# First expert products from three products of rounded halves, the halves made on GpSimd, and the queues written in another order

## Chip, cores, metric

The kernel runs on one Trainium2 chip, on all 8 of its cores. Each core computes two of the sixteen sequences; the cores don't exchange anything. The metric is the device time of the slowest core, in microseconds (us); below, times of single operations are in ns where they say so.

## What is computed

Two layers. In each, the tokens are normalised and go through an attention and through a mixture of experts, whose results are added to the tokens. Each core holds 2 sequences of 256 tokens of width 128.

```python
x  = hidden_states                      # per core: 2 sequences x 256 tokens x 128
xn = layernorm(x)
x  = x + attention0(xn) + mixture0(xn)  # 16 heads of 8, relative positions; x1 = xn + n + n @ mix_w
xn = layernorm(x)
x  = x + attention1(xn) + (attention2(xn), then mixture1)

# a mixture, for the tokens n of one sequence; 8 experts, the two best of each token count
probs = softmax(n @ router_w)
gates = probs where the expert is one of the token's best two, else 0
for e in range(8):
    h   = act(n @ w1[e] + b1[e])        # 128 -> 512; silu in layer 0, gelu in layer 1
    out = out + gates[e] * (h @ w2[e] + b2[e])   # 512 -> 128
```

There are four mixtures on a core: 0 and 1 (layer 0, one for each sequence) and 2 and 3 (layer 1). All 8 experts are computed for all tokens. The first product of an expert, n @ w1[e], is what the change is about.

## The kernel before

There is no scheduler at run time: the table ORDER holds for each engine the sequence of its steps by name, and each engine walks through its own. Semaphores hold the engines together, so a step that waits holds up everything behind it on its engine. The steps that matter here:

- **up.i** on TensorE (function `up`, products at line 1064) is half of an expert's first product: two products of a 128x128 piece of w1 with the 256 tokens, `hidT`, in float32. i runs over 64: 16 for each mixture, so up.0 to up.15 is mixture 0, and so on. Until up.43 its result goes to one PSUM bank, `up_bank`, so up.i waits until ScalarE has read up.i-1. From up.44 it rotates through four banks of `score`.
- **hidden.i**, **tanh.i** on ScalarE (lines 567, 569, 575) and **silu.i** on VectorE (line 1389) make the activation `hT` of it; in layer 1 it is hidden.i alone (Gelu). Changes between Exp and Gelu reload ScalarE's table (line 579).
- **down.i** on TensorE (line 1083) is the second product, for half of the tokens; **add** on VectorE (line 1410) weighs it by the gate.
- **scores**, **subtract**, **values** on TensorE (lines 902 to 915, 956, 975) are layer 0's attention: `partial_max` on VectorE (lines 1270 and 1277) finds maxima, **shift.k** on GpSimd (line 750) spreads them for subtract.k, exp.k follows on ScalarE (line 592). **mask.s** on GpSimd (line 740) makes the masked queries that scores take. **root** on GpSimd (line 714) is the root that each normalisation waits for, in the order in which VectorE asks.
- **most**, **score** on TensorE (lines 1016, 1030) are layer 1's attentions. SyncE brings their operands: **put.a**, **copies.a** (six DMAs) and **maxima.a**.
- **turn_hid.f** transposes a mixture's normalised tokens, **take_hid.f** on ScalarE writes them to `hidT`, from which **logits.f** and the ups start.

Both layers' w1 (`w1`, 2 x 8 experts x 512 columns of float32 for each of the 128 partitions) and w2 are loaded at the start by SyncE, in pieces of four experts (1 MB each), w1 before w2, layer 0 before layer 1; TensorE waits at the first and the fifth expert of a layer for the piece.

Some operands are "float32r" (`f32r`): values rounded on writing, which TensorE multiplies in one pass instead of several. The scores (`ks`, `qm`) are made so before the change already, with the rest that the rounding leaves held in other rows of the same tile.

## Time and profile before

| | us |
|---|---|
| median of 3 runs | 284.73 (284.15 to 285.58) |
| the profiled execution, its own time | 284.13 |
| its slowest core's span (core 0) | 282.3 |
| spans of the 8 cores | 278.3 to 282.3 |
| TensorE busy (share of the span) | 253.6 (90%) |
| VectorE busy | 192.9 (68%) |
| ScalarE busy | 158.1 (56%) |
| GpSimd busy | 61.2 (22%) |

The profile is of one execution, on its slowest core. PE is TensorE's matmuls, PEld its weight loads, DVE VectorE, ACT ScalarE, POOL GpSimd, SP SyncE; a "q" behind a name is the engine's queue of issued instructions. One product of float32 operands leaves two matmul records, one of float32r operands one record: the 128 products of the 64 ups are 256 records. The length of a matmul record includes its way through the array and overlaps the next one; what one costs in a dense row is the distance from start to start.

### The profile page before, as it was taken

The page shows a single profiled execution, that of the slowest core. Times are in us where ns is not written, and L with a number is a line of the kernel's source. Part 1 is how long each engine was busy: PE and PEld are TensorE (multiplying, and loading weights), DVE is VectorE, ACT ScalarE, POOL GpSimd, SP SyncE. Part 2 cuts the span into 40 slices and gives each one's busy share as a digit, 9 for nine tenths or more (in the row PEclk, how much of TensorE's full clock was granted, in tenths as well). Part 3 has the DMA queues.
Part 4 walks back from the last instruction along what each step waited for, and adds up shares of the span by engine and source line. Part 5 has one row for each costly group of instructions (what it writes and reads, how often), then busy time and mean ns, then how long its engine had stood idle before and what let it go on. Part 6 is the DMA issues. An engine that isn't in the chain of part 4 may idle for free.

```text
span 282.3 us, 6203 instructions; the slowest of 8 cores (278.3 to 282.3 us)
## 1 busy us (share of the span) xinstructions
PE 253.6 (90%) x2344; PEld 214.0 (76%) x2344; DVE 192.9 (68%) x474; ACT 158.1 (56%) x309; POOL 61.2 (22%) x70
## 2 busy tenths in 40 slices
PE   0849599899999999999999999879999999999991
PEld 0639478689799978877888777556878767899891
DVE  3688879878787888989899863684688314434324
ACT  2500356673543554668364889782435799992350
POOL 6682323112362553241000020400000003000000
PEclk9977799999999999999999999985999999999998
DMA  6999990000000000131300001540000000000000
GB/s 150 265 308 226 296 277 19 3 0 2 2 2 0 2 0 2 77 113 63 117 11 19 2 19 77 183 120 0 1 20 1 21 2 2 0 2 19 3 0 19
DMA packets 13516, 17.27 MB, mean 61 GB/s; under 512 B 2016, under 2 KB 8560, under 8 KB 13488
## 3 DMA queue, kind: packets, MB, share of 16 engines
q1 hardware_dynamic: 12688, 16.50, 20.0%
q10 hardware_dynamic: 800, 0.39, 0.6%
q8 instruction: 19, 0.31, 0.4%
q14 instruction: 9, 0.07, 0.1%
HBM read 14.00 MB, written 2.36 MB: 58 GB/s over the span
## 4 chain that ended last, share of the span: by engine, by line
PE 70%; DVE 15%; ACT 6%; issue 5%; POOL 1%; DMA 1%; DVEq 1%; ACTq 0%; POOLq 0%
PE up_bank L1064 14%; PE value_bank L1083 9%; PE down_bank L1083 9%; PE score L1064 6%; PE score L915 5%; PE small L847 4%; PE score L1016 3%; PE value_bank L982 3%; PE score L902 2%; PE score L956 2%; PE value_bank L975 2%; DVE hT L1389 2%; PE score L1030 2%; PE small L839 2%; DVE pm L1270 2%
## 5 line engine op out<-in xcount | busy, mean ns | idle before, releaser
L592 ACT ACTIVATE probs<-score 128x1024 f32<-128x1024 f32 x48 | 47.6, 1024 | 12.1 <-PE score L956 8.7
L1064 PE MATMUL up_bank<-hidT,w 128*128 128x256 f32 x176 | 50.1, 409 | 2.4 <-ACT hT L569 2.0
L1310 DVE TENSOR_REDUCE most<-score 128x4 f32<-128x1024 f32 x32 | 38.1, 1221 | 4.0 <-PE score L1016 2.7
L714 POOL TENSOR_TENSOR rstd<-ve,half 128x2 f32<-128x2 f32 x12 | 8.5, 710 | 148.0 <-DVE ve L1210 147.9
L567 ACT ACTIVATE half_up<-up_bank,half_b 128x256 f32<-128x256 f32 x64 | 26.8, 472 | 22.0 <-PE up_bank L1064 21.8
L1064 PEld LDWEIGHTS up_bank<-hidT,w 128*128 128x128 f32 x176 | 31.7, 199 | 8.7 <-ACT hT L569 2.8
L1083 PE MATMUL value_bank<-w,hT 128*128 128x128 f32 x256 | 33.1, 276 | 1.2 <-DVE hT L1389 1.2
L1083 PE MATMUL down_bank<-w,hT 128*128 128x128 f32 x256 | 33.3, 279 | 0.0
L1083 PEld LDWEIGHTS value_bank<-w,hT 128*128 128x128 f32 x256 | 31.2, 192 | 2.4 <-DVE hT L1389 1.6
L1083 PEld LDWEIGHTS down_bank<-w,hT 128*128 128x128 f32 x256 | 31.7, 195 | 1.5 <-issue 0.4
L1389 DVE SCALAR_TENSOR_TENSOR hT<-tanh_up,half_up 128x512 f32<-128x512 f32 x32 | 26.1, 822 | 4.2 <-ACT tanh_up L575 3.0
L750 POOL TENSOR_TENSOR shift<-nm,const 16x512 fp32r<-16x512 f32 x16 | 17.0, 1061 | 48.3 <-DVE nm L1283 48.1
L1270 DVE TRANSPOSE_TENSOR_REDUCE pm<-score 128x16 f32<-128x512 f32 x32 | 22.6, 710 | 3.3 <-PE score L915 2.0
L915 PE MATMUL score<-qx,toep 128*128 128x128 f32 x168 | 23.9, 285 | 0.0
L915 PEld LDWEIGHTS score<-qx,toep 128*128 128x128 f32 x168 | 22.1, 202 | 0.0
L575 ACT ACTIVATE tanh_up<-half_up 128x512 f32<-128x512 f32 x32 | 20.2, 631 | 1.0
L569 ACT ACTIVATE hT<-score,b 128x256 f32<-128x256 f32 x40 | 15.7, 479 | 7.0 <-PE score L1064 6.8
L569 ACT ACTIVATE hT<-up_bank,b 128x256 f32<-128x256 f32 x24 | 10.0, 468 | 17.1 <-PE up_bank L1064 17.1
L1064 PE MATMUL score<-hidT,w 128*128 128x256 f32 x80 | 18.9, 382 | 0.0
L740 POOL TENSOR_TENSOR qm<-qs,const 128x1024 fp32r<-128x1024 f32 x8 | 15.6, 1947 | 11.3 <-PE score L915 11.0
L982 PE MATMUL value_bank<-probs,vz 128*32 128x128 f32 x512 | 17.3, 275 | 0.4 <-DVEq L1413 0.3
L902 PE MATMUL score<-qm,ks 128*128 128x256 f32 x64 | 16.5, 342 | 0.0
(170 smaller groups left out, 396.5 us busy)
## 6 DMA issues: line engine op xcount, KB each, us to landing
w<-in_L_ffn_w SPq DMA_DIRECT2D x2, 1024.0 KB, 10.7
w<-in_L_ffn_We SPq DMA_DIRECT2D x2, 1024.0 KB, 10.5
by_head<-halves SPq DMA_DIRECT2D x4, 512.0 KB, 3.4
ks<-by_head SPq DMA_DIRECT2D x12, 128.0 KB, 3.1
qs<-by_head SPq DMA_DIRECT2D x12, 128.0 KB, 2.9
qs<-mostT SPq DMA_DIRECT2D x4, 128.0 KB, 2.6
rows<-in_rows SPq DMA_DIRECT2D x1, 448.0 KB, 4.4
rows<-in_rows SPq DMA_DIRECT2D x1, 320.0 KB, 5.3
```

Of the source, the lines that this page charges most:

```text
L567: last = act.activation(half_up[:, i % 2, ft % 2, :], src, ACT.Identity, scale=0.5, bias=half_b1[:, at])
L569: last = act.activation(hT[:, e % HIDDEN, ft, :], src, ACT.Gelu, bias=b1[:, 1, at])
L575: act.activation(tanh_up[:, i % 2, :, :], half_up[:, i % 2, :, :], ACT.Tanh).then_inc(tanh_done.sem, 1)
L592: act.activation(probs[:, x % KEPT, :], src[:, :], ACT.Exp, scale=SCALE).then_inc(probs_ready.sem, 1)
L902: last = pe.matmul(view[:, group * GH:(group + 1) * GH, :], ks[:, att % 2, PAIR * heads + group, kb * P:(kb + 1) * P], qm[:, s % 2, group, ...
L915: last = pe.matmul(view[:, :, m * RHO:(m + 1) * RHO], toep[:, at:at + P], qx[:, s // T % 2, :, l0:l0 + RHO], start=False, stop=True, skip_ ...
L982: last = pe.matmul(values_out[GD * n:GD * (n + 1), 0:P], vz[:, att % 2, kb, u, PAIR * (z % G) + e, :], p[:, at:at + P], start=u == kb == 0 ...
L1064: last = pe.matmul(hidden_bank(i)[:, (ft % 2) * L:(ft % 2 + 1) * L], w1[:, layer_of(f), e, ft * P:(ft + 1) * P], hidT[:, f % B, :], start= ...
L1083: last = pe.matmul(down_out[place][:, t * D:(t + 1) * D], hT[:, e % HIDDEN, ft, t * P:(t + 1) * P], w2[:, layer_of(f), e, ft, :], start=ft ...
L1270: last = v.tensor_reduce(pm[:, k % 2, kb * 16:(kb + 1) * 16], score_of(("scores", k))[:, kb * UH * U:(kb + 1) * UH * U].rearrange("p (b c) ...
L1310: v.tensor_reduce(most[:, att % 2, :, PAIR * jp:PAIR * jp + PAIR, g].rearrange("p t e -> p e t"), score_of(("most", m)).rearrange("p (e t ...
L1389: v.scalar_tensor_tensor(hT[:, e % HIDDEN, 2 * pair:2 * pair + 2, :], tanh_up[:, i % 2, :, :], 1.0, half_up[:, i % 2, :, :], ALU.add, ALU. ...
```

## The change

The first product becomes three. w1 is split into `w1_high` (w1 rounded to float32r) and `w1_low` (the rest), the tokens into two parts of `hid_parts` in the same way, and up.i makes high x high, high x low and low x high into the same place in PSUM: six float32r products instead of two float32 ones. It waits for each expert's split.

```diff
-        w1 = sb("w1", [P, 2, E, F])
+        w1_at = nc.sbuf_base
+        w1_raw = sb("w1_raw", [P, E, F])
+        w1_low = nc.alloc_sbuf_tensor_at("w1_low", [P, E, F], f32r, offset=w1_at)
+        w1_high = sb("w1_high", [P, E, F], f32r)
+        hid_parts = sb("hid_parts", [P, B, 2, L], f32r)
...
             for half in range(2):
-                for which in range(2):
-                    load_experts(sp, 1, which, half)
+                load_experts(sp, 1, 1, half)
...
+            def load_up(k):
+                e = slice(2 * k, 2 * k + 2)
+                sp.wait_ge(up_done.sem, up_done.at(1, 2 * (2 * k + 2)))
+                load(sp, up_loaded[1][k], w1_raw[:, e, :], a["L1_ffn_We1"][e].rearrange("e p f -> p e f"))
...
+            def split_w1(i):
+                n, e = divmod(i, E)
+                if n == 0:
+                    if e % EARLY == 0:
+                        pool.wait_ge(up_loaded[0][e // EARLY], counts[up_loaded[0][e // EARLY]])
+                else:
+                    pool.wait_ge(up_done.sem, up_done.at(1, 2 * (e + 1)))
+                    if e % 2 == 0:
+                        pool.wait_ge(up_loaded[1][e // 2], counts[up_loaded[1][e // 2]])
+                raw, high = w1_raw[:, e, :], w1_high[:, e, :]
+                pool.tensor_copy(high, raw).then_inc(w1_rounded.sem, 1)
+                pool.wait_ge(w1_rounded.sem, w1_rounded.at(n, e + 1))
+                pool.tensor_tensor(w1_low[:, e, :], raw, high.bitcast(f32), ALU.subtract).then_inc(w1_split.sem, 1)
+                pool.wait_ge(w1_split.sem, w1_split.at(n, e + 1))
...
             def fill(count, bank):
                 for _ in range(count):
-                    pe.matmul(bank, ones[:, :], ones[:, :], start=True, stop=True)
+                    pe.matmul(bank, ones[:, :], shift[:, 1, :, :].rearrange("p a b -> p (a b)"), start=True, stop=True)
...
             def up(i):
-                if e % EARLY == 0 and pair == 0:
-                    loaded = up_loaded[layer_of(f)][e // EARLY]
-                    pe.wait_ge(loaded, counts[loaded])
+                if pair == 0:
+                    pe.wait_ge(w1_split.sem, w1_split.at(layer_of(f), e + 1))
                 if e == 0 and pair == 0:
-                    pe.wait_ge(hidT_out.sem, hidT_out.at(f, 1))
+                    pe.wait_ge(hid_split.sem, hid_split.at(f, 1))
...
                 for ft in (2 * pair, 2 * pair + 1):
-                    last = pe.matmul(hidden_bank(i)[:, (ft % 2) * L:(ft % 2 + 1) * L], w1[:, layer_of(f), e, ft * P:(ft + 1) * P],
-                                     hidT[:, f % B, :], start=True, stop=True)
+                    for n, (w_part, h_part) in enumerate(((w1_high, 0), (w1_high, 1), (w1_low, 0))):
+                        last = pe.matmul(hidden_bank(i)[:, (ft % 2) * L:(ft % 2 + 1) * L], w_part[:, e, ft * P:(ft + 1) * P],
+                                         hid_parts[:, f % B, h_part, :], start=n == 0, stop=n == 2)
...
+            def split_hid(f):
+                v.wait_ge(hidT_out.sem, hidT_out.at(f, 1))
+                if f >= B:
+                    v.wait_ge(up_done.sem, up_done.at(f - B, 2 * E))
+                v.tensor_copy(hid_parts[:, f % B, 0, :], hidT[:, f % B, :]).then_inc(hid_high.sem, 1)
+                v.wait_ge(hid_high.sem, hid_high.at(f, 1))
+                v.tensor_tensor(hid_parts[:, f % B, 1, :], hidT[:, f % B, :], hid_parts[:, f % B, 0, :].bitcast(f32),
+                                ALU.subtract).then_inc(hid_split.sem, 1)
```

`w1_low` lies over `w1_raw`, so a split is made in place, and there is room for one layer's w1 at a time. Layer 1's comes in four pieces of two experts (512 KB) that SyncE issues once mixture 1's ups have read the places: load_up.0 after up.19, load_up.1 after up.23, load_up.2 after up.27, load_up.3 after up.31. ORDER is new in every engine. On SyncE its start:

```diff
-        put.2 copies.2 put.3 copies.3 maxima.2 maxima.3 put.4 copies.4 put.5 copies.5 maxima.4 maxima.5 store.0 store.1
+        load_up.0 put.2 copies.2 put.3 load_up.1 copies.3 load_up.2 maxima.2 load_up.3 maxima.3 put.4 copies.4 put.5
+        copies.5 maxima.4 maxima.5 store.0 store.1
```

TensorE also gets "fill" steps, products whose results nobody reads: ten and two of 512 columns around the first transpose (they take ones and the zeroed `shift`), and 2, 4, 2 and 2 of 128 columns with `eye` between up.32 and up.34.

On TensorE, around mixture 0's first up, there stood before (L839 turns the normalised tokens, L847 with `rw` is the router's product, L855 a projection of the second sequence):

```order
L839 MATMUL small<-eye,n 128x128 x2
L956 MATMUL score<-shift,ones 128x512 x2
L847 MATMUL small<-rw,hidT 128x8 x2
L1064 MATMUL up_bank<-hidT,w 128x256 x2
L949 MATMUL down_bank<-eye,pm 16x128
L855 MATMUL small<-xT,wk 128x256 x2
L902 MATMUL score<-qm,ks 128x256 x2
L909 MATMUL score<-qm,far_keys 128x256 x2
L1064 MATMUL up_bank<-hidT,w 128x256 x2
```

and now (L876 is the turn, L884 the router, L986 turn_max, L1101 the up):

```order
L876 MATMUL small<-eye,n 128x128 x2
L884 MATMUL small<-rw,hidT 128x8 x2
L986 MATMUL down_bank<-eye,pm 16x128
L1101 MATMUL up_bank<-hid_parts,w_high 128x256 x2
L1101 MATMUL up_bank<-hid_parts,w_low 128x256
L1101 MATMUL up_bank<-hid_parts,w_high 128x256 x2
L1101 MATMUL up_bank<-hid_parts,w_low 128x256
L993 MATMUL score<-shift,ones 128x512 x2
```

up.0 now stands ahead of the first subtract, and the second sequence's transposes and projections, part of which came before it, follow after up.7.

On GpSimd, between mask.1 and shift.2, there stood before:

```order
L740 TENSOR_TENSOR qm<-qs,const 128x1024 x2
L818 TENSOR_SCALAR half_b<-b 128x32
L714 TENSOR_TENSOR rstd<-ve,half 128x2
L770 MEMSET vz 128x2048
L774 MEMSET vz 128x4x8 x2
L714 TENSOR_TENSOR rstd<-ve,half 128x2
L750 TENSOR_TENSOR shift<-nm,const 16x512
L740 TENSOR_TENSOR qm<-qs,const 128x1024
L714 TENSOR_TENSOR rstd<-ve,half 128x2
L750 TENSOR_TENSOR shift<-nm,const 16x512 x2
```

and now, behind mask.1 and the first three splits (of the five splits behind shift.1 the first and the last are shown):

```order
L775 TENSOR_TENSOR qm<-qs,const 128x1024
L785 TENSOR_TENSOR shift<-nm,const 16x512 x2
L755 CAST w_high<-w_raw 128x512
L757 TENSOR_TENSOR w_low<-w_raw,w_high 128x512
...
L755 CAST w_high<-w_raw 128x512
L757 TENSOR_TENSOR w_low<-w_raw,w_high 128x512
L775 TENSOR_TENSOR qm<-qs,const 128x1024
L733 TENSOR_TENSOR rstd<-ve,half 128x2
L785 TENSOR_TENSOR shift<-nm,const 16x512
```

Five splits now stand ahead of mask.3, of the second sequence's first root (L733) and of shift.2.

On GpSimd, around layer 1's splits, now (split 8 stands behind shift.12):

```order
L785 TENSOR_TENSOR shift<-nm,const 16x512 x2
L755 CAST w_high<-w_raw 128x512
L757 TENSOR_TENSOR w_low<-w_raw,w_high 128x512
L785 TENSOR_TENSOR shift<-nm,const 16x512
L755 CAST w_high<-w_raw 128x512
L757 TENSOR_TENSOR w_low<-w_raw,w_high 128x512
L785 TENSOR_TENSOR shift<-nm,const 16x512
L795 CAST ks<-const 128x1024
L800 MEMSET qs 128x1024
L785 TENSOR_TENSOR shift<-nm,const 16x512
```

Behind the last of these rows come splits 10 to 15 and then the root of layer 1's second sequence (root.7), which before followed that shift directly.

## Rows read from the trace of the kernel before

**Rows 1.** The cores: span, and TensorE's mean granted clock.
```profile
core 0: 282.3 us, clock 0.961
...
core 6: 278.3 us, clock 0.979
```

**Rows 2.** Stages: busy PE, PEld, DVE, ACT, POOL (instructions), clock, DMA share, GB/s.
```profile
0.00:35.00 35.00, 20.16 (x90) 17.23 (x91) 25.03 (x67) 9.06 (x19) 19.81 (x31) 0.85 0.90 249
60.00:165.00 105.00, 103.51 (x954) 89.22 (x952) 89.22 (x183) 58.29 (x113) 27.69 (x24) 1.00 0.09 28
165.00:184.00 19.00, 17.61 (x310) 12.70 (x309) 10.83 (x44) 16.57 (x26) 4.86 (x6) 1.00 0.31 105
184.00:220.00 36.00, 33.72 (x230) 27.12 (x227) 25.64 (x46) 18.05 (x41) 0.00 (x0) 0.86 0.10 27
220.00:237.00 17.00, 16.16 (x306) 11.90 (x304) 4.99 (x22) 14.98 (x22) 0.70 (x1) 1.00 0.05 11
237.00:276.00 39.00, 38.60 (x288) 35.41 (x288) 13.51 (x56) 24.72 (x58) 2.15 (x3) 1.00 0.02 4
```

**Rows 3.** The chain of work in order of time: start, length, line, records.
```profile
56.68 0.89 PE score L915 x8
...
268.03 3.46 PE score L1064 x16
271.48 1.78 PE down_bank L1083 x16
```

**Rows 4.** TensorE's groups by form: records, busy us, mean ns; idle before.
```profile
L1064 PE MATMUL up_bank<-hidT,w 128*128 128x256 f32 x176 | 50.1, 409 | 2.4 <-ACT hT L569 2.0 <-ACT half_up L567 0.3
...
L1064 PE MATMUL score<-hidT,w 128*128 128x256 f32 x80 | 18.9, 382 | 0.0
```

**Rows 5.** TensorE's timeline, two float32r pairs and what follows: start, length.
```profile
84.32 0.39 PE L902 MATMUL score<-qm,ks 128*128 128x256 f32 x2
84.55 0.40 PE L909 MATMUL score<-qm,far_keys 128*128 128x256 f32 x2
84.79 0.38 PE L994 MATMUL down_bank<-eye,pv 128*128 128x128 f32 x2
```

**Rows 6.** GpSimd's groups by form: count, busy us, mean ns; idle before.
```profile
L750 POOL TENSOR_TENSOR shift<-nm,const 16x512 fp32r<-16x512 f32 x16 | 17.0, 1061 | 48.3 <-DVE nm L1283 48.1
L740 POOL TENSOR_TENSOR qm<-qs,const 128x1024 fp32r<-128x1024 f32 x8 | 15.6, 1947 | 11.3 <-PE score L915 11.0
...
L801 POOL CAST spread<-spread_once 64x512 fp32r<-64x512 f32 x1 | 0.6, 608 | 1.6 <-DMA spread_once<-in_spread 1.6
```

**Rows 7.** VectorE's timeline: the same step (L1277) twice.
```profile
96.63 0.17 DVE L1277 TENSOR_TENSOR pm<-pm 128x16 f32<-128x16 f32 x1
...
104.87 1.00 DVE L1277 TENSOR_TENSOR pm<-pm 128x16 f32<-128x16 f32 x1
```

**Rows 8.** GpSimd's timeline around the second of them.
```profile
103.79 2.05 POOL L740 TENSOR_TENSOR qm<-qs,const 128x1024 fp32r<-128x1024 f32 x1 [1.50 <-PE score L915]
```

**Rows 9.** VectorE's silu step, the source view of line 1389: ns min/median/max.
```profile
L1389 DVE SCALAR_TENSOR_TENSOR hT<-tanh_up,half_up x32: 647/693/2383, 42.9 to 162.1; 128x512 f32<-128x512 f32 x32
```

**Rows 10.** VectorE's groups: the two steps that GpSimd stretches most.
```profile
L1389 DVE SCALAR_TENSOR_TENSOR hT<-tanh_up,half_up 128x512 f32<-128x512 f32 x32 | 26.1, 822 | 4.2 <-ACT tanh_up L575 3.0 <-DVE res L1410 0.5 <-DVE qx L1244 0.5
...
L1277 DVE TENSOR_TENSOR pm<-pm 128x16 f32<-128x16 f32 x16 | 6.8, 424 | 0.5
```

**Rows 11.** DMA issues: count, KB each, median us from issue to landing.
```profile
w<-in_L_ffn_We SPq DMA_DIRECT2D x2, 1024.0 KB, 10.5
by_head<-halves SPq DMA_DIRECT2D x4, 512.0 KB, 3.4
```

**Rows 12.** TensorE's timeline: the first up.
```profile
38.76 1.11 PE L1064 MATMUL up_bank<-hidT,w 128*128 128x256 f32 x4
```

**Rows 13.** ScalarE's groups: table loads, Gelu into the four banks.
```profile
L569 ACT ACTIVATE hT<-score,b 128x256 f32<-128x256 f32 x40 | 15.7, 479 | 7.0 <-PE score L1064 6.8
L579 ACT ACT_TABLE_LOAD x10 | 12.8, 1283 | 4.1 <-issue 3.9
```

More of the change, by code:

```diff
@@ L94 @@
-        subtract.7 scores.17 turn_values.2 down.10 spread.14 down.11 turn_max.8 scores.18 values.3 spread.15 subtract.8
-        scores.19 turn_values.3 turn_n1.1 up.13 scores.20 up.14 turn_max.9 turn_ao.0 scores.21 mix.1 down.12 down.13
-        subtract.9 o.0 turn_max.10 up.15 values.4 scores.22 subtract.10 scores.23 down.14 down.15 turn_hid.1 turn_max.11
-        scores.24 logits.1 scores.25 subtract.11 up.16 turn_x.2 turn_values.4 scores.26 turn_max.12 up.17 scores.27 qk.2
-        subtract.12 up.18 turn_max.13 values.5 scores.28 scores.29 v.2 turn_values.5 subtract.13 v.3 up.19 values.6
@@ L114 @@
-        values.23 up.50 up.51 up.52 up.53 down.46 down.47 down.48 up.54 up.55 down.49 up.56 down.50 down.51 down.52
-        down.53 down.54 down.55 up.57 up.58 turn_values.22 up.59 down.56 down.57 down.58 down.59 turn_values.23
-        turn_gates.3 up.60 up.61 up.62 up.63 down.60 down.61 down.62 b2.3 down.63 turn_ao.5 o.5
+        fill.10 turn_x.0 fill.2 k.0 turn_n1.0 k.1 q.0 mix.0 q.1 v.0 spread.0 spread.1 spread.2 spread.3 spread.4
+        scores.0 scores.1 scores.2 spread.5 scores.3 turn_max.0 turn_hid.0 logits.0 turn_max.1 up.0 subtract.0 spread.6
@@ new lines @@
+        spread.12 down.10 turn_values.2 scores.16 subtract.7 scores.17 spread.13 up.14 scores.18 turn_max.8 spread.14
+        up.15 scores.19 down.11 down.12 down.13 spread.15 subtract.8 values.3 turn_max.9 mix.1 scores.20 turn_values.3
+        subtract.9 scores.21 turn_ao.0 values.4 scores.22 o.0 turn_max.10 scores.23 turn_values.4 turn_hid.1 down.14
+        down.15 up.16 turn_max.11 subtract.10 logits.1 up.17 scores.24 scores.25 subtract.11 up.18 turn_x.2 turn_max.12
+        values.5 qk.2 turn_values.5 up.19 subtract.12 scores.26 scores.27 qk.3 scores.28 turn_max.13 scores.29 up.20
@@ new lines @@
+        score.4 score.5 turn_values.8 values.9 score.6 score.7 values.10 turn_values.9 turn_x.3 score.8 score.9
+        values.11 turn_values.10 qk.4 score.10 score.11 turn_values.11 values.12 turn_ao.2 score.12 score.13 o.2
+        turn_values.12 values.13 qk.5 values.14 score.14 score.15 turn_values.13 turn_hid.2 turn_values.14 fill.2
+        logits.2 up.32 values.15 most.16 most.17 v.4 up.33 turn_values.15 fill.4 v.5 fill.2 turn_ao.3 fill.2 up.34 o.3
+        most.18 most.19 up.35 down.32 down.33 up.36 most.20 most.21 down.34 up.37 down.35 most.22 most.23 up.38 down.36
@@ L166 @@
+        var_x1.3 divide.20 norm_x1.3 divide.21 split_hid.3 divide.22 take_logits.3 add.22 router.3 add.23 compare.3
+        divide.23 choose.3 var_acc.2 norm_acc.2 add.24 add.25 add.26 add_b2.3 add.27 add.28 add.29 add.30 add.31
+        var_acc.3 add_o.5 norm_acc.3
     """,
     "gpsimd": """
-        root.0 copy_wk.0 spread_copy.0 root.1 far.0 gain_n1.0 mask.0 mask.1 half_b1.0 root.2 place.0 root.3 shift.0
-        mask.2 root.4 shift.1 shift.2 mask.3 shift.3 shift.4 mask.4 shift.5 shift.6 clear.2 mask.5 shift.7 shift.8
@@ L170 @@
[L170 to L171 removed]
+        root.0 copy_wk.0 root.1 far.0 gain_n1.0 place.0 spread_copy.0 mask.0 root.2 half_b1.0 mask.1 split_w1.0
+        split_w1.1 split_w1.2 mask.2 shift.0 shift.1 split_w1.3 split_w1.4 split_w1.5 split_w1.6 split_w1.7 mask.3
+        root.3 shift.2 root.4 shift.3 shift.4 mask.4 gain_n1.1 shift.5 shift.6 mask.5 clear.2 shift.7 shift.8 mask.6
@@ L172 @@
+        shift.9 root.5 shift.10 mask.7 root.6 shift.11 shift.12 split_w1.8 shift.13 split_w1.9 shift.14 clear.3 shift.15
+        split_w1.10 split_w1.11 split_w1.12 split_w1.13 split_w1.14 split_w1.15 root.7 clear.4 root.8 clear.5 gain_hid.2
+        root.9 gain_hid.3 root.10 root.11
     """,
@@ L497, in _ @@
             for what, i in work("sync"):
-                if what == "put":
+                if what == "load_up":
+                    load_up(i)
+                elif what == "put":
                     put(i)
@@ L1087, in _ @@
             pe.wait_ge(ones_ready, 1)
+            pe.wait_ge(shift_ready, 1)
             begun = set()
@@ L1508, in _ @@
                     silu(i)
+                elif what == "split_hid":
+                    split_hid(i)
                 elif what == "low":
```

150 lines of the change are left out of this document (76 added, 74 removed).

## The prediction

> **What bounds the kernel now.** I read the cores first: the slowest has 282.3 us, the fastest 278.3 [rows 1]; the run's time lies 1.8 us above the span. Then busy time by stage [rows 2]. From 60 to 165 us (layer 0's attentions and mixtures, the start of layer 1's) TensorE is busy 103.5 of 105 us, with VectorE's 89.2 beside it. From 165 to 184 and from 220 to 237 us (layer 1's scores) ScalarE has 16.6 of 19 and 15.0 of 17 us: the exponentials set the pace, 16 of them in the second stretch, about 1 us each, and almost no up is in there. From 184 to 220 TensorE has 33.7 of 36 us, from 237 to 276 38.6 of 39. Before 35 us it has only 20.2, at a mean clock of 0.85: it waits for short chains. So work taken off TensorE counts in layer 0 (32 ups), in 184 to 220 us (up.32 to up.43) and at the end (up.44 to up.63), as far as VectorE and ScalarE allow.
>
> **The products: what they save.** Sixteen records of float32 products take 3.46 us in a dense row [rows 3]: 216 ns a record, four records to an up, 0.865 us. The 176 and 80 records of the two groups [rows 4] are 256, or 64 ups. The trace has float32r products of the same 256 columns: two start at 84.32, the next two at 84.55, what follows at 84.79 [rows 5], so 115 to 120 ns each; I take 118. Their weight loads of 128 columns are inside that distance. Six of them are 0.71 us; an up saves 0.155 us, 64 ups 9.9 us (at 115 ns 11.2, at 120 ns 9.3). By stage: layer 0 5.0 us, 184 to 220 us 1.9, the end 3.1.
>
> **What of it stays in layer 0.** GpSimd gets 16 splits. One is a cast of 128x512, which for 64x512 took 0.61 us, and a two-operand step of 512 columns, for which there is 1.06 us (16x512) and half of 1.95 (128x1024), 0.97 [rows 6]; with the gaps 1.7 us, 27 us in all, all before the end of layer 0's mixtures. GpSimd has room for it, but VectorE pays. A step of 0.17 us took 1.00 us [rows 7] when it fell beside GpSimd's mask, 103.79 to 105.84 us [rows 8]; it ended with it. The silu step has a median of 693 ns and a maximum of 2383 [rows 9], with a mean of 822, so 32 x 129 ns = 4.1 us lost, and line 1277 another 16 x (424 - 174) = 4.0 [rows 10]. [...]
>
> These 8 us of stretching lie beside GpSimd's masks (15.6 us), shifts (17.0) [rows 6] and some 12 us of other steps: 0.18 us for each us of GpSimd. 27 us more make 4.9 us more on VectorE; bounds 0 (the splits fall beside steps that read PSUM) and 8 us (0.3 per us). The two split_hid steps of layer 0 add 2 x (0.35 + 0.35) = 1.4 us, by half of silu's 0.69, which is twice as wide. VectorE was at 85% from 60 to 165 us: with 5 us less on TensorE and 6 us more on VectorE both are bounds at once. I let this cost 3 us of the 5.0 (0 to 6).
>
> **Waits behind the splits.** GpSimd's row is strict, so three places count.
> (a) Five splits stand ahead of mask.3, the second sequence's root and shift.2: 5 x 1.7 + 1.95 + 0.7 + 0.7 (the normalisation) = 11.9 us from shift.1 to turn_x.1. For this time TensorE has the rows from subtract.1 to turn_x.1: six ups (4.3 us), four downs of eight records at 111 ns (3.6) and four scores, three with eight records of line 915 (0.89 us) and two float32r products, one with four of these (together 3.9) [rows 3]: 11.8 us and some small products. It just holds, cost 0; six silus of 0.69 us in GpSimd's way would make it 3 (0 to 3).
> (b) Split 8 waits for load_up.0, issued after up.19, and shift.13 stands behind it. 512 KB landed in 3.4 us, 1 MB among other loads in 10.5 [rows 11]; I take 4, then 1.7 + 1.06, so 6.8 us, against 5.5 us that TensorE has between up.19 and subtract.13. Cost 1.3 (0 to 2.5).
> (c) load_up.3 is issued after up.31; then splits 14 and 15, root.7 and norm_x.3: 4 + 3.4 + 0.7 + 0.7 = 8.8 us until turn_x.3. In between TensorE has four downs (3.6 us) and six scores, each of which waits for an exponential of 1 us: over 8.8 with three rows of values. Cost 0 (0 to 1.5).
> copies.3 behind load_up.1 has over 10 us until most.8 and costs nothing. The sum is 1.3 us (0 to 7); I count 1.5. Layer 1's w1 gone from the first loads frees 2 MB of DMA that nobody waits for: nothing.
>
> **The order at the start.** Before, the first up comes at 38.76 us [rows 12], behind the second sequence's projections. Now the first sequence's tokens go first: turn_hid.0, take_hid.0, split_hid.0, and up.0 can start near 29 us; of the split weights the first are there by about 23 us (mask.1 at 21 us, one split). Mixture 0 fills TensorE where it waited. But VectorE is at 25.0 of 35 us there [rows 2], so I count 2 us (a gain of 6 to a loss of 2). The ten fills of 512 columns, at half clock 427 ns each, are over before the first transpose at 6.7 us. [...] Core 6 ran at 0.979 instead of 0.961 and was 4.0 us faster [rows 1]. I take 1 us (0 to 4).
>
> **Layer 1.** From 184 to 220 us the 12 ups save 1.9 us; split_hid.2 adds 0.7 us ahead of up.32, beside logits.2, and the single `up_bank` waits for ScalarE, whose share is unchanged: 1.4 us stays. At the end 20 ups save 3.1 us. ScalarE's Gelus come at 15.7 / 40 x 2 = 0.79 us an up [rows 13] against now 0.71 for the product, so bursts of ups wait for ScalarE; but its order has two table loads of 1.28 us fewer there (router_exp.3 and top_exp.3 stand together), which covers the burst. 3.1 us stays, with 1.5 and 4.5 as bounds.
>
> **The sum.** From 284.1 us, the profiled time: -5.0 + 3.0 (layer 0's products, VectorE) + 1.5 (waits) - 2.0 (start) - 1.0 (clock) - 1.4 - 3.1 (layer 1) = -8.0, so 276.1 us. The median of the runs lies 0.6 us above the profiled run: 276.7; I say 276.5.
>
> **Rivals.**
> *More of it arrives, 271.5.* The start gains 5, the clock 2, VectorE costs 2, the waits (a) to (c) nothing, layer 1 as above: -5.0 + 2 - 5 - 2 - 4.5 = -14.5, so 269.6 at most and 270.2 as a median; with the start at 4 and the clock at 1.5, about 271.5. For it: TensorE's 15 idle us in the first 35. Against it: VectorE has 25 us of work in them.
> *VectorE is the bound of layer 0, 283.* The 5.0 us are given back and one more, the waits cost 2, the start and the clock nothing: -5.0 + 6.0 + 2.0 - 4.5 = -1.5, with the 0.6 of the median 283.2. For it: the stretched steps [rows 7 to 10] and 89.2 us of VectorE's work in 105. Against it: it is idle for 16 of them, and a stretch hurts only where TensorE waits for that step.
> *GpSimd's row is the bound, slower, 289.* One mechanism: the splits ahead of mask.3, shift.13 and root.7 reach TensorE in all three places, 7 us; the stretched VectorE takes back the 5.0 us, and with the second sequence late the start loses 2: -5.0 + 5.0 + 7 + 2 - 4.5 = +4.5. It decides when (a) needs clearly more than 12 us, that is from 1.8 us a split on. For it: TensorE's cover in (a) is equal to the need. Against it: GpSimd was idle for 221 of 282 us.
> *The new products don't run at 118 ns.* The trace has them only in pairs. At 144 ns each an up would be 0.865 us again and nothing saved: 276.5 + 9.9 = 286.4. The pairs have other weights for each product, which speaks against it; it is part of the slower case.
>
> **How the numbers follow.** The forecast, 276.5 (273 to 281), has 0.50. More arrives (below 273): 0.17. VectorE's bound, 281 to 285.5: 0.18, of which half lies below 283.3. GpSimd's row or dear products: 0.15. A measurement of this kernel can tell 0.5%, 1.4 us, from no change: faster is below 283.3 us, 0.50 + 0.17 + 0.09 = 0.76; within it 0.09; slower, above 286.1, 0.15. The range for 8 in 10 leaves out the lower part of the second case (below 270, 0.08) and the upper part of the last (above 288, 0.10).
>
> **What would show it.** Up rows: start to start 118 ns, six to an up, 0.71 us. GpSimd busy 61 + 27 = 88 us. Silu's mean up from 822 to about 950 ns, its median as before. The first up near 29 us. TensorE's waits ahead of turn_x.1, subtract.13 and turn_x.3: about 1 us each or nothing; over 3 us each would be the slower case. The end stage 3 us shorter with two table loads fewer. I am wrong where an up is not near 0.71 us, or where the share of GpSimd's time that VectorE pays is far from 0.18.

## The result, and the profile after

The changed kernel takes 289.65 us (median of 4 runs, 288.41 to 291.12) against 284.56 for the kernel before in the same job: 1.0152 times the time, interval 1.0107 to 1.0197. It is slower by 4 to 5 us (1.5% by the ratio, 5.1 us by the medians), where 276.5 was forecast. In some of the jobs below single executions were disturbed; the ratios leave these out, and so they count, not the medians.

The profiled run had 291.12 us. Its cores (answer to [rows 1]), fastest and slowest:

```profile
core 2: 282.2 us, clock 0.970
...
core 4: 288.5 us, clock 0.962
```

The page of core 4: busy time, and the chain that ended last.

```profile
PE 253.8 (88%) x2504; PEld 220.5 (76%) x2504; DVE 205.8 (71%) x482; ACT 154.4 (54%) x305; POOL 94.0 (33%) x102
...
PE 55%; DVE 32%; issue 6%; DMA 3%; POOL 1%; ACT 1%; SPq 1%; DVEq 1%; POOLq 0%; ACTq 0%
```

The chain of the kernel before:

```profile
PE 70%; DVE 15%; ACT 6%; issue 5%; POOL 1%; DMA 1%; DVEq 1%; ACTq 0%; POOLq 0%
```

TensorE is as busy as before (253.6), although its ups got cheaper; VectorE has 12.9 us more, GpSimd 33. A third of the chain is VectorE's now, where it was 15%. By stage (columns as in [rows 2]):

```profile
0.00:35.00 35.00, 24.60 (x106) 19.47 (x107) 24.09 (x60) 8.57 (x19) 27.15 (x39) 0.85 0.87 214
35.00:60.00 25.00, 20.48 (x167) 18.94 (x167) 20.59 (x44) 13.55 (x29) 14.18 (x13) 0.86 0.19 53
60.00:165.00 105.00, 95.81 (x905) 85.03 (x904) 90.91 (x183) 53.79 (x107) 40.43 (x36) 1.00 0.15 43
...
237.00:276.00 39.00, 38.81 (x464) 35.56 (x457) 16.27 (x66) 28.82 (x62) 2.88 (x4) 1.00 0.02 5
276.00:289.00 13.00, 6.93 (x60) 6.54 (x58) 4.50 (x16) 2.01 (x6) 0.69 (x1) 0.93 0.04 10
```

TensorE is now idle for 9 us between 60 and 165 us, where it was idle for 1.5, and for 4.5 between 35 and 60. The groups of GpSimd and VectorE that carry the forecast's terms:

```profile
L757 POOL TENSOR_TENSOR w_low<-w_raw,w_high 128x512 fp32r<-128x512 f32 x16 | 21.0, 1310 | 1.3
...
L755 POOL CAST w_high<-w_raw 128x512 fp32r<-128x512 f32 x16 | 10.8, 677 | 31.1 <-DMA w_raw<-in_L_ffn_We 30.3
...
L1442 DVE SCALAR_TENSOR_TENSOR hT<-tanh_up,half_up 128x512 f32<-128x512 f32 x32 | 26.3, 831 | 2.4 <-ACT tanh_up L592 1.4 <-DVE res L1463 0.3 <-DVE vp L1267 0.2
...
L1435 DVE TENSOR_TENSOR hid_parts<-hidT,hid_parts 128x256 fp32r<-128x256 f32 x4 | 3.3, 830 | 0.1
```

A split is 1.99 us, some 2.1 with its gaps, where 1.7 was forecast. The silu's mean hardly rose (822 to 831 ns; 950 forecast). Most of the stretch is in other steps. VectorE's timeline on core 4 from 35 to 44 us, mixture 0's router (start, length):

```profile
35.46 0.17 DVE L1390 RECIPROCAL red<-red 128x2 f32<-128x2 f32 x1
35.66 1.19 DVE L1391 TENSOR_TENSOR prob<-prob,red 128x16 f32<-128x16 f32 x1
...
38.18 1.31 DVE L1403 TENSOR_TENSOR cmp<-prob 128x64 f32<-128x64 f32 x1
...
40.27 1.31 DVE L1242 TENSOR_TENSOR cmp<-cmp 128x128 f32<-128x128 f32 x1
...
43.52 0.17 DVE L1417 TENSOR_TENSOR gate<-prob,sel 128x16 f32<-128x16 f32 x1
```

GpSimd beside it, splits 4 to 6, and then TensorE, from its first up on:

```profile
35.54 1.28 POOL L757 TENSOR_TENSOR w_low<-w_raw,w_high 128x512 fp32r<-128x512 f32 x1
...
38.12 1.28 POOL L757 TENSOR_TENSOR w_low<-w_raw,w_high 128x512 fp32r<-128x512 f32 x1
...
40.18 1.26 POOL L757 TENSOR_TENSOR w_low<-w_raw,w_high 128x512 fp32r<-128x512 f32 x1
```

```profile
31.48 0.77 PE L1101 MATMUL up_bank<-hid_parts,w_high 128*128 128x256 f32 x2 [1.07 <-DVE hid_parts L1435]
...
43.75 0.38 PE L876 MATMUL small<-eye,gate 128*8 128x128 f32 x2 [2.55 <-DVE gate L1417]
46.10 2.04 PE L1120 MATMUL down_bank<-w,hT 128*128 128x128 f32 x8 [1.97 <-issue]
```

The 1.07 us ahead of the first up are for split_hid.0, whose second step is stretched too:

```profile
30.23 1.15 DVE L1435 TENSOR_TENSOR hid_parts<-hidT,hid_parts 128x256 fp32r<-128x256 f32 x1
```

Each stretched step of the router ends as the split's second step beside it ends: 36.85 and 36.82, 39.49 and 39.40, 41.58 and 41.44 us. TensorE then waits twice, at 43.75 and 46.10 us, 4.5 us in all, and its granted clock for the 25 us is 0.86. The first wait is for the gates. The second ends when silu.1 does: down.0 needs it, and it took 1.63 us (44.37 to 46.00) instead of 0.69, beside mask.3. Here it is with the silu after it, and the mask:

```profile
44.37 2.23 DVE L1442 SCALAR_TENSOR_TENSOR hT<-tanh_up,half_up 128x512 f32<-128x512 f32 x2
```

```profile
43.53 1.92 POOL L775 TENSOR_TENSOR qm<-qs,const 128x1024 fp32r<-128x1024 f32 x1
```

For the experiments I also use the median over the eight cores of the time at which a step starts. It comes from one profiled execution of each kernel and so has no interval:

```
                          silu.31  exp.31  exp.32  exp.47    end
before                      163.1   182.5   216.1   234.2  280.4
e3 (old order, products)    162.2   181.7   215.4   233.5  278.0
e2 (new order, old prod.)   159.9   180.1   215.7   232.7  278.3
e1 (new order, products)    161.1   181.1   216.5   233.5  276.1
after                       170.6   190.9   226.1   243.1  285.7
```

silu.31 ends layer 0, exp.31 to exp.32 holds ups 32 to 43, exp.47 to the end holds ups 44 to 63.

### The profile page after: what moved, and what is told of

It is laid out like the page before. It is cut to its first block, busy times and chain, and to the rows that moved or that the text cites. A ratio compares the mean times of both kernels' runs of the same rounds, so it can differ in the third digit from the quotient of the medians.

```text
span 288.5 us, 6601 instructions; the slowest of 8 cores (282.2 to 288.5 us)
## 1 busy us (share of the span) xinstructions
PE 253.8 (88%) x2504; PEld 220.5 (76%) x2504; DVE 205.8 (71%) x482; ACT 154.4 (54%) x305; POOL 94.0 (33%) x102
## 4 chain that ended last, share of the span: by engine, by line
PE 55%; DVE 32%; issue 6%; DMA 3%; POOL 1%; ACT 1%; SPq 1%; DVEq 1%; POOLq 0%; ACTq 0%
PE down_bank L1120 10%; PE value_bank L1120 8%; PE up_bank L1101 7%; PE score L1101 5%; DVE hT L1442 4%; PE value_bank L1019 4%; DVE pm L1312 4%; PE small L884 3%; PE score L1067 3%; DMA toep<-in_toep 3%; PE score L1053 3%; DVE most L1352 2%; PE value_bank L1012 2%; PE score L952 2%; DVE qx L1286 2%
## 5 line engine op out<-in xcount | busy, mean ns | idle before, releaser
L584 ACT ACTIVATE half_up<-up_bank,half_b 128x256 f32<-128x256 f32 x64 | 26.8, 472 | 38.3 <-PE up_bank L1101 25.7
L733 POOL TENSOR_TENSOR rstd<-ve,half 128x2 f32<-128x2 f32 x12 | 9.2, 766 | 102.0 <-DVE ve L1252 101.9
L1101 PE MATMUL up_bank<-hid_parts,w_high 128*128 128x256 f32 x176 | 38.0, 309 | 2.6 <-issue 1.3
L1101 PEld LDWEIGHTS up_bank<-hid_parts,w_high 128*128 128x128 f32 x176 | 28.5, 198 | 5.9 <-issue 3.5
L785 POOL TENSOR_TENSOR shift<-nm,const 16x512 fp32r<-16x512 f32 x16 | 17.6, 1100 | 46.2 <-DVE nm L1325 45.8
L1120 PEld LDWEIGHTS value_bank<-w,hT 128*128 128x128 f32 x256 | 30.6, 192 | 0.8
L1101 PE MATMUL up_bank<-hid_parts,w_low 128*128 128x256 f32 x88 | 25.4, 289 | 0.0
L757 POOL TENSOR_TENSOR w_low<-w_raw,w_high 128x512 fp32r<-128x512 f32 x16 | 21.0, 1310 | 1.3
L755 POOL CAST w_high<-w_raw 128x512 fp32r<-128x512 f32 x16 | 10.8, 677 | 31.1 <-DMA w_raw<-in_L_ffn_We 30.3
L1019 PE MATMUL value_bank<-probs,vz 128*32 128x128 f32 x512 | 18.1, 285 | 0.4 <-DVEq L1466 0.2
L586 ACT ACTIVATE hT<-score,b 128x256 f32<-128x256 f32 x40 | 15.2, 496 | 6.2 <-PE score L1101 6.0
```

The lines of the kernel that those rows point to most:

```text
L584: last = act.activation(half_up[:, i % 2, ft % 2, :], src, ACT.Identity, scale=0.5, bias=half_b1[:, at])
L586: last = act.activation(hT[:, e % HIDDEN, ft, :], src, ACT.Gelu, bias=b1[:, 1, at])
L757: pool.tensor_tensor(w1_low[:, e, :], raw, high.bitcast(f32), ALU.subtract).then_inc(w1_split.sem, 1)
L1019: last = pe.matmul(values_out[GD * n:GD * (n + 1), 0:P], vz[:, att % 2, kb, u, PAIR * (z % G) + e, :], p[:, at:at + P], start=u == kb == 0 ...
L1101: last = pe.matmul(hidden_bank(i)[:, (ft % 2) * L:(ft % 2 + 1) * L], w_part[:, e, ft * P:(ft + 1) * P], hid_parts[:, f % B, h_part, :], st ...
L1120: last = pe.matmul(down_out[place][:, t * D:(t + 1) * D], hT[:, e % HIDDEN, ft, t * P:(t + 1) * P], w2[:, layer_of(f), e, ft, :], start=ft ...
```

## Experiments

Theory A: the splits on GpSimd cost VectorE, and through it TensorE, more than the products save. Theory B: the order, the fills or the late loads cost it. Ratios are to the kernel before, with 95% intervals. "Core medians" are times as in the table above; not all have a row there.

**Parts alone.** e1 keeps only expert 0's split, whose weights all ups read; e2 has the changed order with the old products; e3 the old order with three float32r products, from one expert's split of 128 columns.

```diff
-... mask.1 split_w1.0 split_w1.1 split_w1.2 mask.2 ... (e1)
+... mask.1 split_w1.0 mask.2 ...
-for n, (w_part, h_part) in enumerate(((w1_high, 0), (w1_high, 1), (w1_low, 0))): ... (e2)
+last = pe.matmul(..., w1_raw[:, e, ft * P:(ft + 1) * P], hidT[:, f % B, :], start=True, stop=True)
-last = pe.matmul(..., w1[:, layer_of(f), e, ...], hidT[:, f % B, :], start=True, stop=True) (e3)
+for n, (w_part, h_part) in enumerate(((w1_high, 0), (w1_high, 1), (w1_low, 0))):
+    last = pe.matmul(..., w_part[:, 0, :], hid_parts[:, 0, h_part, :], start=n == 0, stop=n == 2)
```

> The changed kernel without its splits on GpSimd but for the first expert's: all ups multiply that one expert's split weights (so the expert results are not the reference's), everything else as in the changed kernel (order, loads, split_hid, fills, three products). Theory A, the splits on GpSimd are the cause (they stretch VectorE's steps and stand ahead of masks, shifts and roots): 15 x 2.1 us of GpSimd work gone, the time falls from 289.7 to 277 to 280 us, and the router's chain of VectorE steps after up.0 is back at 0.2 us a step. Theory B, the new order of TensorE and VectorE is itself dearer: 287 to 290 us.

> The changed kernel's order, fills and loads with the old products: two float32 products an up from the loaded weights, no splits on GpSimd or VectorE. Theory A: the order by itself is worth about nothing, 283 to 287 us, and the distance to the run with one split is what the products save, 7 to 9 us. Theory B: 292 us or more, since the order loses and the dearer products come on top.

> The kernel before, in its old order, with three float32r products an up and split_hid, from a 128-column piece of one expert's weights that GpSimd splits once (so the expert results are not the reference's); hid_parts has one place instead of two. It shows what the cheaper products are worth where nothing else changes. Theory A: 9.9 us less on TensorE of which 7 to 8 arrive, 276 to 278 us. If VectorE is already the bound of layer 0, only layer 1's share arrives: 280 to 282 us.

Measured: e1 281.11 us, 0.988 (0.9835 to 0.9924); e2 282.93, 0.9955 (0.9925 to 0.9986); e3 282.93, 0.9944 (0.9906 to 0.9983). The fifteen splits cost 8.5 us (289.65 - 281.11; 7.7 by the ratios, 9.6 by core medians); B falls. The products together with their split_hid are worth 1.8 us in either order, not 6.5. The products without split_hid were not run.

**The fills.** e4 is the changed kernel without them.

```diff
-fill.10 turn_x.0 fill.2 k.0 ... fill.2 logits.2 ... fill.4 v.5 fill.2 turn_ao.3 fill.2
+turn_x.0 k.0 ... logits.2 ... v.5 turn_ao.3
```

> The changed kernel without its fill products. Theory A, fills only hold the clock: 289.5 to 292 us, with a lower granted clock before 35 us. A rival, the fills themselves delay the first transposes and the rows around up.32 (ten plus two at the start end with the first transpose): 286 to 288 us.

287.88 us, 1.0143 (1.0091 to 1.0195): the interval overlaps the changed kernel's. No gain and no cost of the fills can be told: the medians differ by 1.8 us, the core medians by 1.2, the ratios by 0.1%. Nor do they show in the clock: the median of the cores' granted clocks is 0.85 from 0 to 35 us and 0.95 from 184 to 220 us, in both kernels.

**Queue, wait or hold-off.** All three on e1: e6 has two memsets for each split, e10 real splits into a place that nobody reads, e11 three casts.

```diff
+pool.memset(blanks[:, 0:640], 0.0); pool.memset(blanks[:, 0:1400], 0.0)                 (e6)
+pool.tensor_copy(free_high, w1_raw[:, e, :]); pool.tensor_tensor(free_low, ..., ALU.subtract)  (e10)
+for n in range(3): pool.tensor_copy(free_high[:, n, :], w1_raw[:, e, :])                (e11)
```

> As e1_one_split (281.1), with two memsets of 640 and 1400 columns (about 0.6 and 1.3 us, they write SBUF and read nothing) in the place of each split but expert 0's, with the same waits. Nobody waits for them. Memsets keep GpSimd's row as late as the splits did, but read no SBUF. If the 8.5 us are the queue's (steps behind the splits come late), the time is 288 to 290. If they come from VectorE being held off by steps that read SBUF, it is 281 to 283. In between, the parts can be read off.

> As e6_blanks (281.1), but the memsets are real splits again: the same cast and the same step of two operands, which read the loaded weights and write a place of their own that nobody reads or waits for. If the 8.5 us come from VectorE held off by GpSimd's reading, the time is that of the changed kernel, 288 to 290. If they come from TensorE waiting for the split weights, it is 281 to 282.5.

> As e10_unwaited_splits, but each split is three casts of 512 columns (0.61 us each, 1.9 us together, one input from SBUF) in the place of a cast and a step of two operands. If any GpSimd step that reads SBUF holds VectorE off, the time is as with real splits, 287 to 290. If only steps with two inputs do, as far as the casts' own 0.61 us go it is 281 to 283.

Measured: e6 0.9866 (0.9811 to 0.992), 281.09 us; e10 1.0174 (1.0111 to 1.0237); e11 1.0062 (1.0008 to 1.0116). Ends by core medians: 277.6, 286.3, 281.6. e6's two memsets take 0.63 and 1.27 us, and their rows in the trace show no input (`MEMSET blanks<-`); all thirty take 28.5 us, e10's thirty steps, which read SBUF (`w_raw`), 29.7 (medians of the cores). As long a row on GpSimd costs nothing in time; the same row with reading costs 8.7 us, though nobody waits for a split in e10. e11's 45 casts, 0.61 us each and 30.2 to 30.7 us in all, cost 4.0. VectorE's busy time rises with it, by 8.1 us from e6 to e10 (200.0 to 208.1, medians of the cores). In e6 and e10, core 4, the same router step and its neighbour:

```profile
35.22 0.17 DVE L1414 TENSOR_TENSOR prob<-prob,red 128x16 f32<-128x16 f32 x1
...
37.02 0.29 DVE L1265 TENSOR_TENSOR cmp<-cmp 128x128 f32<-128x128 f32 x1
```

```profile
34.86 1.18 DVE L1415 TENSOR_TENSOR prob<-prob,red 128x16 f32<-128x16 f32 x1
...
39.47 1.32 DVE L1266 TENSOR_TENSOR cmp<-cmp 128x128 f32<-128x128 f32 x1
```

And the window from 35 to 60 us, e6 and then e10 (core 4):

```profile
35.00:60.00 25.00, 24.41 (x217) 22.59 (x216) 23.32 (x58) 16.93 (x35) 14.54 (x13) 1.00 0.22 59
```

```profile
35.00:60.00 25.00, 20.86 (x166) 19.12 (x166) 20.47 (x43) 13.38 (x28) 13.46 (x12) 0.86 0.07 22
```

The gates come 3.7 us later (gate at 39.02 in e6, 42.72 in e10), TensorE waits for them and then for silu.1, as above, and its mean clock falls from 1.00 to 0.86. The clock in the traces is either 1.00 or 0.50, and a record of the old up's products starts 216 ns after the last one at 1.00 and 427 ns at 0.50 (kernel before). So 0.86 is 7 of 25 us at half clock, 3.5 us of work at the most. exp.4 is 6.2 us later by core medians (63.9 and 70.1), more than the gates. How much of that is the clock's, the cores of the changed kernel show: from the gates to exp.4 the four with 0.86 take 27.3 to 27.8 us, the one with 1.00 takes 25.7; in e10 four with 0.86 take 27.5 to 27.7, one with 0.96 takes 25.8. So the clock costs some 2 us there.

**Place.** The complete changed kernel with layer 0's splits elsewhere on GpSimd:

```diff
-shift.1 split_w1.3 split_w1.4 split_w1.5 split_w1.6 split_w1.7 mask.3 root.3 shift.2 root.4 shift.3
+shift.1 split_w1.3 mask.3 root.3 split_w1.4 ... split_w1.7 shift.2 root.4 shift.3                     (e5)
+shift.1 split_w1.3 mask.3 root.3 shift.2 root.4 shift.3 split_w1.4 split_w1.5 ... shift.5 split_w1.6 split_w1.7  (e9)
+shift.1 split_w1.3 mask.3 root.3 split_w1.4 shift.2 root.4 shift.3 split_w1.5 ... shift.5 split_w1.6 split_w1.7  (e15)
```

> The changed kernel with splits 4 to 7 moved behind mask.3 and the root on GpSimd (split 3 stays ahead of them); every step is still there. Theory A1 (layer 0's splits cost because the small VectorE steps of the router and of the second sequence stand beside them, 35 to 46 us): mask.3 waits for TensorE's scores.4 anyway, so the splits move into the 9.6 us in which GpSimd sat idle before shift.2 (46.6 to 56.2 us) and some 3 to 5 of the 8.5 us that the splits cost come back: 284.5 to 287. Theory A2 (any 20 us of splits in the first 60 us cost the same, wherever they stand, since VectorE is short of time throughout): 289 to 290. Theory A3 (the price is the queue, mask.3 and the root coming late): 283 to 285.

> The changed kernel, complete, with splits 4 and 5 behind shift.3 and splits 6 and 7 behind shift.5 on GpSimd; split 3 stays behind shift.1. In e5_mask_first the splits had been put ahead of shift.2, and the chain of waits ran through GpSimd there (mask, root, four splits, shift: 14 us in a row); in the changed kernel it ran through VectorE's router steps (34.4 to 43.7 us, against 34.0 to 39.2 us beside the memsets of e6_blanks). In the new places GpSimd is idle for 5.9 and 7.7 us in e1_one_split, and no chain of small VectorE steps is beside them. If the price is one of place (what stands beside or behind the splits), 4 to 7 of the 7 us of layer 0's first 60 us come back: 282.5 to 286. If each us of a step that reads SBUF costs the same wherever it stands, 288 to 290.

> The changed kernel, complete, with split 3 behind shift.1, split 4 between the root behind mask.3 and shift.2, split 5 behind shift.3, splits 6 and 7 behind shift.5: each in a gap of GpSimd's row and ahead of the up that reads it. If place is what the price hangs on: 3 to 6 us of layer 0's 6.3 come back, 283.5 to 286.5. If the price is paid wherever the splits stand: 288.5 to 290.

Measured: e5 1.0218 (1.0168 to 1.0267), e9 1.0157 (1.0096 to 1.0218), e15 1.0046 (1.0004 to 1.0088). I missed twice. In e5 the chain of waits (start, length) goes through GpSimd itself, from the mask to shift.2:

```profile
43.54 1.06 POOL rstd L733
44.59 0.05 issue
44.65 0.62 POOL w_high L755
...
45.34 1.61 POOL w_low L757
...
47.69 1.78 POOL w_low L757
...
52.87 1.27 POOL w_low L757
...
54.21 1.38 POOL shift L785
55.59 0.04 issue
55.63 0.73 PE score L993 x2
```

The four splits there take 9.5 us, not some 8.1 as in the changed kernel, since GpSimd's steps are held up too: both `w_low` steps of 1.6 and 1.8 us, for 1.3, fell beside silus. In e9 split 4 comes too late for up.8:

```profile
53.68 1.27 POOL w_low L757
54.95 0.04 issue
55.00 1.65 PE up_bank L1101 x6
```

e15 has every split in a gap and ahead of its up: 4.1 us come back by core medians (end 281.6 for 285.7), 3.0 by the ratios, whose intervals don't overlap. Place matters, but only one of the three new places gained by it.

**Which engine is the pace.** e8 is e3 with one product for three; e13 and e14 are the kernel before, with half of each silu, and with memsets for masks.

```diff
-for n, (w_part, h_part) in enumerate(((w1_high, 0), (w1_high, 1), (w1_low, 0))):   (e8)
+for n, (w_part, h_part) in enumerate(((w1_high, 0),)):
-v.scalar_tensor_tensor(hT[:, e % HIDDEN, 2 * pair:2 * pair + 2, :], tanh_up[:, i % 2, :, :], ...)  (e13)
+v.scalar_tensor_tensor(hT[:, e % HIDDEN, 2 * pair, :], tanh_up[:, i % 2, 0, :], ...)
-pool.tensor_tensor(qm[:, s % 2, :, :, :], qs[...], const[...], ALU.mult)            (e14)
+pool.memset(qm[:, s % 2, :, :, :].bitcast(f32), 1.0); pool.memset(qm[:, s % 2, :, :, :].bitcast(f32), 0.0)
```

> As e3_old_order_products (282.9: the order before, rounded operands), but one float32r product in the place of three, so an up is two products of 118 ns, 0.24 us in place of 0.71; the result leaves the two small parts out. It takes 30 us more off TensorE, 15 of them in layer 0. If TensorE is the bound of layer 0 and the end, as the forecast had it, 256 to 262. If layer 0 goes by VectorE and ScalarE, and the end by ScalarE's Gelus, the saved time hardly arrives: 274 to 280.

> The kernel before, with each silu over one half of its columns (the other half of hT stays as it was set at the start, so the result is another): some 0.35 us less on VectorE for each of 32 silus, 11 us in layer 0, none off TensorE. If VectorE is the pace of layer 0, as e8_one_product leads me to think, 4 to 8 us come off: 277 to 281. If TensorE is the pace, as the forecast had it, no more than 1 us: 283.5 to 285.

> The kernel before, with two memsets of 1024 columns (0.95 us each) in the place of each of the eight masks (1.9 us, it reads SBUF with two inputs); the masked queries are zero, so the result is another. GpSimd's row stays as long, but 15.6 us of reading are gone from it. By e10 against e6, 31 us of split steps cost 8.6 us, 0.28 us per us, so if the masks already cost in the kernel before what the splits cost: 4 us less, 280 to 282. If the hold-off hurts only where splits stand: 284 to 285.

Measured: e8 278.63 us, 0.9757 (0.9708 to 0.9806); e13 0.9995 (0.9958 to 1.0031); e14 0.9834 (0.9783 to 0.9885), 280.37 us. Thirty us less of products than in e3 gave 4.3 us (282.93 to 278.63), 1.8 of them by silu.31. TensorE got a lower clock for it, 0.94 over the profiled run for 0.97. From 60 to 165 us that is little (e3 and then e8, slowest core of each):

```profile
60.00:165.00 105.00, 102.71 (x1012) 91.19 (x1011) 90.81 (x188) 59.60 (x117) 27.91 (x24) 1.00 0.09 28
```

```profile
60.00:165.00 105.00, 96.21 (x922) 82.38 (x922) 90.75 (x189) 60.69 (x118) 28.73 (x24) 0.98 0.09 28
```

The 0.02 are 2 us of work at most, and TensorE sits idle for 8.8 us there, so in layer 0 the clock doesn't hide the saving. From 184 to 220 us (0.81 to 0.91, for 0.91 to 0.97 in e3) and from 237 to 270 us (0.95 for 1.00) it may hide a part.

Half silus took 9 us from the silu group and gave nothing; a memset of `hT` at the start delays the first silus by 1.5 us, and that is all they can have won. Masks that read nothing gave 3.9 us by core medians (4 expected): a mask was one step of 1.95 us with two inputs (`qm<-qs,const`), 15.6 us in all, and is two memsets of 0.95 us now (`qm<-`), 15.2 in all. Beside them the small step of [rows 10] is whole again (core 4 of e14):

```profile
L1276 DVE TENSOR_TENSOR pm<-pm 128x16 f32<-128x16 f32 x16 | 3.1, 196 | 0.5
```

So neither the amount of TensorE's work alone nor that of VectorE's alone is the pace of layer 0; taking from both at once was not tried. Short chains (scores, maxima, shift, subtract, exponential; the router), and what holds a step in them, fit all of these runs: e13 and e14 take 8.9 us off the silus (with 3.5 of memset added) and 6.0 us off VectorE as a whole, and only the second gains. My second theory, VectorE's load, fell with e13. The masked queries of e14 are zeros, but its cores' mean granted clock is that of before (0.974 and 0.973), so the clock has no part in it.

**Better versions.** e7: old products in layer 0, new ones in layer 1, whose splits stand behind shift.15 and root.7. e12: e2 without fills. e16: e12 with each mask as four one-input steps. e17: e7 without fills, with these masks. e18: e7 without fills, with splits 12 to 15 behind gain_hid.2.

```diff
-shift.15 ... root.7 clear.4 root.8 clear.5 gain_hid.2 root.9
+shift.15 split_w1.8 ... split_w1.11 root.7 split_w1.12 ... split_w1.15 clear.4 ...        (e7)
+shift.15 split_w1.8 ... split_w1.11 root.7 clear.4 root.8 clear.5 gain_hid.2 split_w1.12 ... split_w1.15 root.9   (e18)
+for h in range(GH):                                                                        (e16, e17)
+    last = pool.tensor_scalar(qm[:, s % 2, :, h, :], qs[...], const[:, HMASK + h:HMASK + h + 1], None, ALU.mult)
```

> Correct candidate: the changed kernel with layer 0's ups as two float32 products from the loaded weights (no splits of layer 0, no split_hid.0 and .1), layer 1's ups from three products, and its eight splits moved behind shift.15: four ahead of root.7 and four behind it. If layer 0's products save nothing and layer 1's save what the order alone did not bring (e1 to e2: 1.8 us), and splits there are free once they stand in a stretch where GpSimd is idle: 281 to 282.5. If layer 1's products save the 4.5 us that the prediction gave them: 278.5 to 280. If layer 1's splits cost about 2 us wherever they stand: 283 to 285.

> Correct candidate: e2_order_alone (the changed order with the old float32 products, 282.9, ratio 0.9955) without the fill steps. e4_no_fills lay 1.8 us below the changed kernel, with intervals that overlap. If the fills cost as much here: 281 to 282, ratio about 0.990. If they are worth nothing: 282.5 to 283.5, as e2_order_alone. If they keep the clock up: 284 to 286.

> Correct candidate: e12_order_no_fills (ratio 0.990), with each mask on GpSimd as four steps of 128x256 with one tensor input and one column of factors, in the place of one step of 128x1024 with two inputs. e14 got 1.7% from masks that read nothing. e11's casts cost 3.9 us where real splits cost 8.7. If the price goes with the second input: half of e14's gain, ratio 0.980 to 0.985. If every reading step costs the same: 0.988 to 0.992, or worse where the four steps are longer than the one (1.9 us).

> Correct candidate: e7_layer1_products (ratio 0.991) without fills and with the masks of e16_one_input_masks. If the gains add up (fills 0.5%, masks as in e16, layer 1's products what they gave in e7 against e2, 0.5%): ratio 0.975 to 0.982. If layer 1's products give nothing over the order alone: as e16.

> Correct candidate: e7_layer1_products (ratio 0.991) without fills, and with splits 12 to 15 behind the last step of gain_hid.2 (from about 186 us, where GpSimd is idle for 52 us and VectorE has maxima that read PSUM and the router's comparison, whose gates are needed late). up.40, the first that reads them, comes at about 205 to 214 us. If the splits cost by what they stand beside, the 3.5 us of e7 come back and the 3.1 us of the end stage stay: 278.5 to 280, ratio 0.978 to 0.983. If every reading step costs wherever it stands: 281 to 282.5, ratio 0.987 to 0.992.

Measured: e7 0.9909 (0.9876 to 0.9941); e12 0.9903 (0.9856 to 0.995); e16 0.9944 (0.9915 to 0.9974); e17 0.9933 (0.9901 to 0.9964); e18 281.33 us, 0.9904 (0.9875 to 0.9934). e7, e12 and e18 beat both kernels, by 1% and 2.5%, and can't be told apart. Of e18's 3.1 us at the end (45.7 us from exp.47 to the end in e12, 42.6 in e18), 2.5 had been lost by exp.47. e16's masks hold off none of VectorE's small steps (below), yet it ends 2.4 us behind e12 by core medians. Each mask is longer, four steps of 0.97 us for one of 1.9; I take that to be the reason, but no run separates it, and the ratios overlap.

## Why the prediction was wrong, by its own steps

- *The products: what they save.* Right in rate (117 to 119 ns from start to start where the clock is whole, 118 forecast; an old product was two records of 216 ns), and in the end stage: exp.47 to the end is 46.2 us before, 42.6 after, 3.6 less (3.1 forecast; 3.0 of it from e2 to e1).
- *What of it stays in layer 0.* This term failed, twice over. I had put -5.0 + 3.0, a gain of 2. The products with their split_hid gained 0.9 by silu.31 (e3), and with the new order cost 1.2 (e2 to e1), where split_hid.0 stands on the way to up.0 (29.5 us in e2, 30.9 in e1) and, in the changed kernel, TensorE waits 1.07 us for it (row at 31.48). Layer 0's two split_hid were mis-sized as well: 3.8 us (0.28, 1.15, 1.94 and 0.42 for their four steps, the same with one split as with sixteen) for 1.4. e8 shows why so little of the saving arrives: layer 0 does not go at TensorE's rate. TensorE's 103.5 busy us of 105 [rows 2] misled me; a matmul row is also full when the next item always comes just in time.
- *The price of GpSimd's time.* This is the step that turned the gain into a loss. Its size was wrong first: the splits add 9.3 us to VectorE (198.5 in e1, 207.8 after, medians of the cores) or 8.1 (e6 to e10), at or above the bound of 8 where 4.9 was forecast. For the 29.9 us of fifteen splits that is 0.27 to 0.31 us each, not 0.18. The 0.18 was an average over masks, shifts and other steps, and the masks alone are worth 6.0 us of VectorE for their 15.6 (before to e14), 0.38. Then how I turned it into time: "a stretch hurts only where TensorE waits for that step" was meant as relief, but the splits stood beside exactly such a chain, the router's, and the clock fell too. I let products and stretch together leave a gain of 2 us in layer 0; the fifteen splits cost 9.5 us by silu.31. I had spread the price evenly over the silus. Their mean is 774 ns in e1 and 834 after (medians of the cores), 1.9 us of the 9.3; the new order had first taken it down from 823.
- *Waits behind the splits.* (a) cost 0, as forecast, though by accident: TensorE had been held by the gates already, and e6 shows the row's length nearly free (silu.31 at 161.9 us, 161.1 in e1). When the hold-off was moved away (e5), a wait of this kind appeared. (b) and (c), which e6 has and e1 has not, put e6's end 1.5 us behind e1's by core medians (277.6 and 276.1), but not its time (281.09 and 281.11 us): between 0 and the 1.5 forecast.
- *The order at the start.* up.0 came at 31.5 us on core 4 (29 forecast). The order is worth 3.2 us by silu.31 (e2), where 2.0 and 1.0 for the clock were forecast: about right in sum. But the fills have no part in it: without them (e12) silu.31 is at 160.3, with them at 159.9. The first ten started 427 ns apart from the second on (from 2.0 us on core 4), and the tenth ended at 6.62 us, just ahead of the first transpose. No run shows that fills raise the clock, a part of what the 1.0 stood for: before 35 us the median of the cores is 0.85 with them and without (after, e4), and 0.83 with them for 0.90 without in the new order with the old products (e2, e12).
- *Layer 1, 184 to 220 us.* -1.4 forecast. From exp.31 to exp.32 there are 33.6 us before and 35.2 after; the order alone makes it 35.6 (e2), so it costs 2.0, which no term had. Which of its moves does it stays open; leaving the fills out gives back 0.8 (34.8 in e12).
- *The rivals.* The slower one came closest in time (289), for the wrong reason: GpSimd's row as the bound is refuted by e6, and its second half, that the 5.0 us of layer 0 don't arrive, came true without the stretched VectorE that it names: in e3, with a single small split, 0.9 of them arrive. "VectorE is the bound", as a load, is refuted by e13. The missing rival was a hold-off on one chain.

The sum, by core medians: order -3.2, products in layer 0 +1.2, splits +9.5 by silu.31 (e1 to after, 161.1 to 170.6), silu.31 to exp.31 +0.9, to exp.32 +1.6, to exp.47 -1.1, the end -3.6: +5.3, and 280.4 to 285.7 is 5.3.
